# Token lists of an expert stage made on chip, expert loads queued together, constants loaded in parts

## The chip, the cores and the metric

The kernel runs on one core of one Trainium2 chip, as one launch. The metric is the device time of that launch in microseconds. Three runs of the kernel before gave 1326.61, 1328.22 and 1329.43 us; the median is 1328.22.

The names of the engines in the profile are PE (TensorE, the matrix engine; PEld is its weight load), DVE (VectorE), ACT (ScalarE), POOL (GpSimd) and SP (the sync engine, which only issues DMAs). A name with a q behind it, such as SPq, is an engine's instruction queue.

## The reference

Input x has 8 batches of 256 tokens with 256 features, 2048 tokens in all; a context has 8 x 77 rows. Six sublayers follow each other, each with a residual and a layer norm:

1. `a0`: attention with one softmax over 256 keys, whose q/k weights can be multiplied with each other once;
2. `x0`: cross attention over the context, 16 heads;
3. `f`: a feed-forward layer of width 1024 with fixed-point rounding and a piecewise-linear GELU;
4. `l`: causal linear attention, 8 heads;
5. `x1`: cross attention, 16 heads, masked;
6. `m`: causal attention with a convolution and rotary positions, and then a mixture of four experts.

What the change touches is the experts. For each token

```
h = layernorm(x) * ln2_w + ln2_b
e = argmax(h @ router_w)                     # one of 4 experts
gate, value = split(h @ expert_wv[e])        # 256 -> 2 x 1024
out = layernorm(x + (silu(gate) * value) @ expert_proj[e])   # 1024 -> 256
```

Each token needs only its own expert. All is float32.

## The kernel before

**Two parts.** `part_one` computes everything up to the router's scores. Its steps for all eight batches are written as small functions for each engine; `in_order` sorts them by due times in the table `DUE`, and each engine's program is the sorted list, with semaphores between the engines. It leaves the residual rows and the normalised rows in HBM (`residual_dram`, `h2_dram`, written by SP batch by batch), and the scores in SBUF (`logits`, 128 x 16 x 4, token t*128+p at partition p, column t). `part_two` is a second block of programs, which begins when all engines have ended the first.

**Start of part one.** SP issues all first loads in the order of its program: the f32 constants `cf` (line 1630), the raw q/k weights `raw_qk`, batch 0 of x, the value and projection weights, four small bias columns, the bf16 constants `cb` (line 1638), batches 1 to 7 of x, the context, the masks, and all other weights. `cf` and `cb` share the semaphore `consts_loaded`. TensorE's first step, `setup_turn` (lines 391 to 400), transposes `raw_qk` with the identity that lies in `cf`; it and ScalarE wait for `consts_loaded` to reach 32, so for both. `setup_product` follows (line 406), and after a wait for `a0_loaded` (six DMAs, the columns among them) line 411 multiplies the columns with a constant. VectorE waits for `a0_loaded` before it centres the projection weights (lines 1173 to 1176).

**Part two, routing.** VectorE turns the scores into a one-hot table `oh` (lines 1851 to 1858). TensorE counts with two products of 0/1 matrices, `upper` within a column of 128 tokens and `ones` over it (lines 1760, 1761). VectorE sums the totals over the 16 columns (line 1866, each addition waits for the one before, by `link`), finds how many tiles of 128 rows each expert fills (`ntile`) and where its first tile stands (`base`), and so the row of each token among 19 tiles x 128 rows (`place`, `row`, and as integer `row_i`, line 1879). Tiles are filled by one expert only, so some rows stay empty.

To turn "row of each token" into "token of each row", GpSimd goes through HBM: it fills the table `token_of_row` with the number 2048 for nobody (line 1939), scatters the token numbers with 16 indirect DMAs (line 1943), waits for all, and reads the table back (line 1947). VectorE casts it, TensorE transposes it (line 1764), and VectorE writes `target` and `source` as integers (lines 1890, 1891); `source` signals that gathers may begin.

**Part two, expert loads.** Of the twelve pieces of expert weights (two halves up and one down per expert), five are loaded in part one (lines 1679, 1680). The other seven (1 MB each) are issued at line 1749 by `load_experts`, four on SP and three on ScalarE. Each queue first waits for `cleared`, the end of the filling of the table, and before each further load for the landing of the one before. TensorE waits for all of them, and for `sources`, before the first tile.

**Part two, the tile loop.** For each of 19 tiles GpSimd gathers 128 rows of h (`gather` of `hg`, line 1953) and of the residual (`xg`), TensorE transposes them (line 1773), multiplies with the expert's up weights (line 1786, 16 matmul records), ScalarE applies Silu (line 1828), VectorE multiplies with the other half (line 1901), TensorE transposes the product (line 1779) and multiplies with the down weights (line 1795), and VectorE and GpSimd normalise and scatter the rows to the output (line 1967). TensorE does tile n's up product ahead of tile n-1's down product.

## Time and profile before

| | |
|---|---|
| device time of the profiled execution | 1327.17 us |
| its span, first to last instruction | 1325.3 us |
| mean granted TensorE clock | 0.916 |
| PE busy | 1099.6 us (83%) |
| PEld busy | 770.8 us (58%) |
| DVE busy | 641.6 us (48%) |
| ACT busy | 463.7 us (35%) |
| POOL busy | 136.1 us (10%) |
| DMA, whole span | 38.00 MB, mean 29 GB/s |

Part one goes up to about 1026 us of the span; part two takes the rest. The page cuts the span into 40 slices of 33 us; a digit is the busy share in tenths, and PEclk the granted TensorE clock in tenths of full speed:

```profile
## 2 busy tenths in 40 slices
PE   5997898978878799968887899999985029999995
...
PEclk9998968799998899998997899999996559999998
DMA  7400000000000000000000300000000840111110
```

The first slice, and the 32nd and 33rd, are those in which TensorE works least. A reader should look at busy shares first, then at the slices, and then ask in windows and timelines what the idle engine waited for. Times in a timeline count from the span's start. A DMA's "landing" is the time from the start of its issue until its semaphore shows that all has arrived.

### The profile page before, as it was taken

To read this page: it belongs to the slowest core of one execution; us is meant where nothing else is said; L and a number is where in the kernel's file an instruction comes from. 1 tells how busy PE (TensorE), PEld (TensorE's weight loads), DVE (VectorE), ACT (ScalarE), POOL (GpSimd) and SP (SyncE) were. 2 spreads that over 40 slices of the span, in tenths; PEclk is the share of its full clock that TensorE was granted. 3 is DMA by queue.
4 is the path that set the end of the run, shared out by engine and by line. 5 is a ranking of instruction groups with operands and counts; after the bars stand their busy time and mean duration, and the time that the engine had idled before them with its cause. 6 is when DMAs were issued, how large, how long until landed. Compare 5 with 4: busy or idle time off the path is not lost. (4 is left out here: it accounts for less than half of the span.)

```text
span 1325.3 us, 20746 instructions
## 1 busy us (share of the span) xinstructions
PE 1099.6 (83%) x8561; PEld 770.8 (58%) x8562; DVE 641.6 (48%) x1046; ACT 463.7 (35%) x701; POOL 136.1 (10%) x236
## 2 busy tenths in 40 slices
PE   5997898978878799968887899999985029999995
PEld 4885565657667677745554566666653015666663
DVE  2345222248988633356776557667763102332231
ACT  1332424457666444523444233333332001111110
POOL 0000000000000000010000000000000412333432
PEclk9998968799998899998997899999996559999998
DMA  7400000000000000000000300000000840111110
GB/s 258 115 1 0 1 1 1 1 1 0 0 1 1 0 1 1 1 10 4 6 4 1 159 2 18 17 18 17 18 25 25 137 98 20 31 29 36 36 36 15
DMA packets 29948, 38.00 MB, mean 29 GB/s; under 512 B 9062, under 2 KB 26348, under 8 KB 28845
## 3 DMA queue, kind: packets, MB, share of 16 engines
q1 hardware_dynamic: 24333, 26.59, 7.1%
q0 software_dynamic: 3312, 7.11, 1.9%
q10 hardware_dynamic: 2224, 3.15, 1.2%
q8 instruction: 62, 1.02, 0.3%
q14 instruction: 17, 0.14, 0.0%
HBM read 30.52 MB, written 6.70 MB: 28 GB/s over the span
## 5 line engine op out<-in xcount | busy, mean ns | idle before, releaser
L1786 PE MATMUL ps<-w_up,hT 128*128 x304 | 135.8, 600 | 0.6 <-ACT hT L1819 0.6
L1786 PEld LDWEIGHTS ps<-w_up,hT 128*128 128x128 f32 x304 | 57.1, 193 | 65.9 <-issue 65.8
L1901 DVE TENSOR_TENSOR hid<-ps,silu 128x1024 f32<-128x1024 f32 x19 | 23.3, 1225 | 116.9 <-ACT silu L1828 116.9
L381 PE MATMUL ps<-big,w_up 128*128 128x256 f32 x320 | 76.8, 385 | 0.8 <-ACT big L904 0.8
L381 PE MATMUL ps<-XT,w_up 128*128 128x256 f32 x256 | 64.3, 401 | 12.3 <-ACT big L1000 10.6
L634 PE MATMUL ps<-big,vexp 77*32 77x256 f32 (+2 forms) x1024 | 58.0, 376 | 18.1 <-ACT big L991 9.3
L1795 PE MATMUL ps<-w_down,hidT 128*128 x304 | 70.5, 386 | 2.8 <-DVE hidT L1895 2.8
L1795 PEld LDWEIGHTS ps<-w_down,hidT 128*128 128x128 f32 x304 | 58.9, 194 | 19.1 <-issue 11.7
L660 PE MATMUL ps<-XT,w_up 128*128 128x256 f32 x256 | 64.4, 408 | 6.0 <-ACT rstd L939 5.4
L381 PE MATMUL ps<-oT,w_up 128*128 128x256 f32 x192 | 60.7, 471 | 8.8 <-DVE oT L1345 8.1
L381 PEld LDWEIGHTS ps<-big,w_up 128*128 128x128 f32 x320 | 59.0, 190 | 12.6 <-issue 4.4
L1316 DVE TENSOR_REDUCE mx<-ps 128x8 f32<-128x2048 f32 (+1 forms) x24 | 54.9, 2289 | 21.7 <-PE ps L819 20.8
L1345 DVE TENSOR_TENSOR oT<-ps,rden 128x512 f32<-128x512 f32 x24 | 16.6, 692 | 100.7 <-ACT rden L1016 100.7
L381 PEld LDWEIGHTS ps<-XT,w_up 128*128 128x128 f32 x256 | 49.0, 198 | 25.5 <-issue 19.2
L634 PE MATMUL ps<-big,cf 77*32 77x256 f32 (+2 forms) x1024 | 63.1, 398 | 0.0
L660 PEld LDWEIGHTS ps<-XT,w_up 128*128 128x128 f32 x256 | 52.6, 208 | 17.5 <-issue 6.1
L1828 ACT ACTIVATE silu<-ps 128x1024 f32<-128x1024 f32 x19 | 19.4, 1023 | 121.1 <-PE ps L1786 121.1
L674 PE MATMUL ps<-big,w_up 128*128 128x256 f32 x256 | 60.2, 389 | 0.8 <-DVE big L1391 0.8
L373 PE MATMUL ps<-w_up,big 128*128 128x256 f32 x192 | 50.0, 406 | 12.7 <-DVE big L1252 6.9
L1007 ACT ACTIVATE big<-ps 128x2048 f32<-128x2048 f32 x24 | 45.1, 1879 | 41.9 <-PE ps L847 41.4
L1015 ACT ACTIVATE rden<-ps 128x512 f32<-128x512 f32 x24 | 14.3, 597 | 127.9 <-PE ps L634 127.9
L381 PEld LDWEIGHTS ps<-oT,w_up 128*128 128x128 f32 x192 | 43.5, 235 | 22.7 <-DVE oT L1345 14.0
(248 smaller groups left out, 2063.2 us busy)
## 6 DMA issues: line engine op xcount, KB each, us to landing
w_up<-in_e_up SPq DMA_DIRECT2D x7, 1024.0 KB, 9.0
XT<-in_x SPq DMA_DIRECT2D x8, 256.0 KB, 6.2
w_up<-in_f_w SPq DMA_DIRECT2D x2, 1024.0 KB, 8.3
residual_rows<-big SPq DMA_DIRECT2D x8, 256.0 KB, 2.1
h_rows<-big SPq DMA_DIRECT2D x8, 256.0 KB, 2.1
w_down<-in_e_down SPq DMA_DIRECT2D x2, 1024.0 KB, 14.4
w_down<-in_e_down ACTq DMA_DIRECT2D x2, 1024.0 KB, 10.8
w_up<-in_e_up ACTq DMA_DIRECT2D x1, 1024.0 KB, 25.6
```

Of the source, the lines that this page charges most:

```text
L373: last = pe.matmul(dst[:, tt, :], lhs[:, kt, tt * P:tt * P + P], rhs[:, kt, :], start=kt == 0, stop=kt == KT - 1)
L381: last = pe.matmul(dst[:, m, :], weight[:, kt, m * P:m * P + P], rhs[:, kt, :], start=kt == 0, stop=kt == KT - 1)
L634: last = pe.matmul(ps[j][32 * g:32 * g + 32, o + first:o + S], lhs, p, start=i == 0, stop=i == len(todo) - 1)
L660: last = pe.matmul(ps[j][:, S * m:S * m + S], wt["f_w1"][:, kt, P * m:P * m + P], XT[:, b, kt, :], start=kt == 0, stop=kt == KT - 1)
L674: last = pe.matmul(bank(j, e)[:, 0:S], wt["f_w2"][:, m, e * P:e * P + P], hidden[:, m, :], start=m == 0, stop=m == FF0 // P - 1)
L1007: act.activation(part(j, 2048 * i, 2048), ps[j][:, :], ACT.Exp, scale=HD ** -0.5)\
L1316: dve.tensor_reduce(dst, src, AX, ALU.max).then_inc(sem(f"m_max{i}"), 1)
L1345: dve.tensor_tensor(oT[j][:, :], bank(j, 0), rden[j][:, :], ALU.mult).then_inc(sem("att_oT"), 1)
L1786: mm = pe.matmul(ps[0][:, 512 * c:512 * c + 512], hT[:, kt, :], w_up[:, kt, bass.ds(e * (2 * FFE) + 512 * c, 512)], start=kt == 0, stop=kt ...
L1795: mm = pe.matmul(ps[1][:, 1536:1536 + D], hidT[:, P * m:P * m + P], w_down[:, m, bass.ds(e * D, D)], start=m == 0, stop=m == FFE // P - 1)
L1828: act.activation(silu[:, :], ps[0][:, 0:FFE], ACT.Silu).then_inc(sem("silu"), 1)
L1901: dve.tensor_tensor(hid[:, :], ps[0][:, FFE:2 * FFE], silu[:, :], ALU.mult).then_inc(sem("expert_hidden"), 1)
```

## The change

Three things change.

**Token lists on chip.** The HBM table, its filling, the 16 scatters and the read-back are gone. VectorE sums the one-hot table over the columns before the products (`seen`, four doubling rounds of a copy and an addition), so that a third small product adds the columns' totals in PSUM and the 16 linked additions go. From `row` it makes `beyond` (row at or past each tile's edge), `tile_of` and `in_tile`, and from these 0/1 matrices `hits` (token by row in tile, bf16) and two tables `ids` (token's tile, with its number within the column plus one, and with its column's number). 16 products of `hits` and `ids` sum up in PSUM to the token of each row. Where nobody is, the sum is 0; `source` becomes 0 there (it was 2047) and `target` 2048. `target` has a signal of its own, which GpSimd waits for between its first two gathers.

**Expert loads.** `load_experts` issues all its loads one after the other, without waiting for `cleared` or for the load before. ScalarE loads the Silu table first thing in part two.

**Constants in parts.** `cf` is reordered and cut: the first 384 columns (identity, mean, ones) come first and signal `first_loaded`; the rest comes after batch 1 of x and signals `consts_loaded`; `cb` comes after all of x and counts with the masks. Waits for `consts_loaded` are added where the rest is first used: TensorE's `prep_ctx`, ScalarE's first layer norm, VectorE's `mask_rows`, GpSimd's first `cross_kz`.

The diff, cut to its core:

```diff
-for _n, _w in (("ident", P), ("allow", P), ("upper", P), ("ones", P), ("mean", P), ("block", P), ("onesexp", 64),
+for _n, _w in (("ident", P), ("mean", P), ("ones", P), ("allow", P), ("upper", P), ("block", P), ("onesexp", 64),
...
+CF_FIRST = 3 * P
...
             def setup_turn(b):
-                pe.wait_ge(sem("consts_loaded"), 32)
+                pe.wait_ge(sem("first_loaded"), 16)
                 pe.wait_ge(sem("a0_raw_loaded"), 16)
...
             act.preload_act_table_set(EXP_SET)
-            act.wait_ge(sem("consts_loaded"), 32)
+            act.wait_ge(sem("first_loaded"), 16)
...
+                    if s == "a0" and b == 0:
+                        act.wait_ge(sem("consts_loaded"), 16)
...
-            sp.dma_start(cf[:, :], a["cf"]).then_inc(sem("consts_loaded"), 16)
+            sp.dma_start(cf[:, 0:CF_FIRST], a["cf"][:, 0:CF_FIRST]).then_inc(sem("first_loaded"), 16)
             sp.dma_start(raw_qk, matrix(a["a0_qkv"][:, 0:2 * D])).then_inc(sem("a0_raw_loaded"), 16)
             load_x(0)
...
-            sp.dma_start(cb[:, :], a["cb"]).then_inc(sem("consts_loaded"), 16)
-            for b in range(1, B):
+            load_x(1)
+            sp.dma_start(cf[:, CF_FIRST:], a["cf"][:, CF_FIRST:]).then_inc(sem("consts_loaded"), 16)
+            for b in range(2, B):
                 load_x(b)
+            sp.dma_start(cb[:, :], a["cb"]).then_inc(sem("masks_loaded"), 16)
...
     def load_experts(engine, loads, signal):
-
-        engine.wait_ge(sem("cleared"), 16)
-        for i, (dst, src) in enumerate(loads):
-            if i:
-                engine.wait_ge(sem(signal), 16 * i)
+        for dst, src in loads:
             engine.dma_start(dst, src).then_inc(sem(signal), 16)
...
         pe.wait_ge(sem("one_expert"), 1)
-        flat = oh[:, :, :].rearrange("p t e -> p (t e)")
-        pe.matmul(ps[0][:, 0:NT * E], const("upper"), flat, start=True, stop=True)
-        pe.matmul(ps[1][:, 0:NT * E], const("ones"), flat, start=True, stop=True).then_inc(sem("counts"), 1)
+        pe.matmul(ps[0][:, 0:NT * E], const("upper"), flat, start=True, stop=False)
+        pe.wait_ge(sem("seen"), 1)
+        pe.matmul(ps[0][:, 0:NT * E], const("ones"), seen[0][:, 0:NT, :].rearrange("p t e -> p (t e)"),
+                  start=False, stop=True)
+        pe.matmul(ps[1][:, 0:E], const("ones"), seen[0][:, NT, :], start=True, stop=True).then_inc(sem("counts"), 1)
+
+        pe.wait_ge(sem("ids"), 1)
+        for t in range(NT):
+            if t % 4 == 0:
+                pe.wait_ge(sem("hits"), t // 4 + 1)
+            last = pe.matmul(ps[1][:, 512:512 + 2 * TILES], hits[:, t, :], ids[:, t, :, :].rearrange("p a k -> p (a k)"),
+                             start=t == 0, stop=t == NT - 1)
+        last.then_inc(sem("tokens"), 1)
         pe.wait_ge(sem("rows_known"), 1)
-        pe.wait_ge(sem("tokens_float"), 1)
-        pe.transpose(ps[0][:, 0:TILES], tokens[:, :], ident[0:TILES, 0:TILES]).then_inc(sem("tokens_by_tile"), 1)
...
     def _(act):
+        act.preload_act_table_set("silu_and_others")
         load_experts(act, [down_of[1], up_of[2], down_of[3]], "experts_act")
...
+        link(dve.tensor_copy(seen[0][:, 1:NT + 1, :], oh[:, :, :]))
+        for i, step in enumerate((1, 2, 4, 8)):
+            src, dst = seen[i % 2], seen[1 - i % 2]
+            dve.tensor_copy(dst[:, 0:step + 1, :], src[:, 0:step + 1, :])
+            last = dve.tensor_tensor(dst[:, step + 1:NT + 1, :], src[:, step + 1:NT + 1, :], src[:, 1:NT + 1 - step, :],
+                                     ALU.add)
...
-        for t in range(NT):
-            link(dve.tensor_tensor(before[:, t + 1, :], tot[:, t, :], before[:, t, :], ALU.add))
...
-        dve.tensor_copy(row_i[:, :], row[:, :]).then_inc(sem("row_of_token"), 1)
+        link(dve.tensor_tensor(beyond[:, :, :], row[:, :].unsqueeze(2).broadcast_to([P, NT, TILES + 1]),
+                               const("edge").unsqueeze(1).broadcast_to([P, NT, TILES + 1]), ALU.is_ge))
+        link(dve.tensor_reduce(tile_of[:, :], beyond[:, :, 1:TILES + 1], AX, ALU.add))
+        link(dve.scalar_tensor_tensor(out=in_tile[:, :], in0=tile_of[:, :], scalar=-float(P), in1=row[:, :],
+                                      op0=ALU.mult, op1=ALU.add))
+        for i in range(4):
+            g = slice(4 * i, 4 * i + 4)
+            dve.tensor_tensor(hits[:, g, :], in_tile[:, g].unsqueeze(2).broadcast_to([P, 4, P]),
+                              const("iota").unsqueeze(1).broadcast_to([P, 4, P]), ALU.is_equal).then_inc(sem("hits"), 1)
+            if i == 0:
+                link(dve.tensor_tensor(mine[:, :, :], beyond[:, :, 0:TILES], beyond[:, :, 1:TILES + 1], ALU.subtract))
+                dve.tensor_scalar(ids[:, :, 0, :], mine[:, :, :], const("nth"), None, ALU.mult)
+                dve.tensor_tensor(ids[:, :, 1, :], mine[:, :, :],
+                                  const("iota")[:, 0:NT].unsqueeze(2).broadcast_to([P, NT, TILES]), ALU.mult)\
+                    .then_inc(sem("ids"), 1)
...
+        dve.wait_ge(sem("tokens"), 1)
+        link(dve.tensor_copy(token[:, :], ps[1][:, 512:512 + TILES]))
+        link(dve.scalar_tensor_tensor(out=token[:, :], in0=ps[1][:, 512 + TILES:512 + 2 * TILES], scalar=float(P),
+                                      in1=token[:, :], op0=ALU.mult, op1=ALU.add))
+        dve.tensor_scalar(source[:, :], token[:, :], -1.0, 0.0, ALU.add, ALU.max).then_inc(sem("sources"), 1)
+        link(dve.tensor_scalar(nobody[:, :], token[:, :], 0.0, float(N + 1), ALU.is_equal, ALU.mult))
+        dve.scalar_tensor_tensor(out=target[:, :], in0=token[:, :], scalar=-1.0, in1=nobody[:, :], op0=ALU.add,
+                                 op1=ALU.add).then_inc(sem("targets"), 1)
...
-        pool.dma_start(token_dram.rearrange("(p t) o -> p (t o)", p=P), nobody[:, :]).then_inc(sem("cleared"), 16)
-        pool.wait_ge(sem("cleared"), 16)
-        pool.wait_ge(sem("row_of_token"), 1)
-        for t in range(NT):
-            pool.indirect_dma_start(out=token_dram, out_offset=bass.IndirectOffsetOnAxis(ap=row_i[:, t:t + 1], axis=0),
-                                    in_=token_i[:, t:t + 1], in_offset=None, bounds_check=ROWS - 1,
-                                    oob_is_err=True).then_inc(sem("tokens_written"), 16)
-        pool.wait_ge(sem("tokens_written"), 16 * NT)
-        pool.dma_start(tokens_i[:, :], token_dram.rearrange("(t p) o -> t (p o)", p=P)).then_inc(sem("tokens_read"), 16)
         pool.wait_ge(sem("sources"), 1)
...
         gather(hg, h2_dram, idx_h, slice(0, 1), "h_gathered", "h_index", 1)
+        pool.wait_ge(sem("targets"), 1)
         gather(xg, residual_dram, idx_x, slice(0, 1), "x_gathered", "x_index", 1)
```

## Rows read from the trace of the kernel before

**Rows 1.** Windows of the late part: us, busy time per engine, clock, DMA share, GB/s.

```profile
1035.00:1078.00 43.00, 0.00 (x0) 0.00 (x0) 0.91 (x5) 0.00 (x0) 16.40 (x17) 0.50 0.86 136
1078.00:1097.00 19.00, 11.26 (x29) 5.36 (x29) 1.70 (x4) 2.96 (x4) 5.02 (x8) 0.72 0.09 26
...
1142.00:1280.00 138.00, 137.77 (x511) 86.15 (x512) 40.22 (x73) 24.37 (x37) 54.99 (x96) 1.00 0.11 33
```

**Rows 2.** Chain of waits, 1055 to 1084: start us, us, what.

```profile
1055.46 15.94 DMA token_of_row<-token_i,row_i
...
1071.68 6.51 DMA tokens_i<-token_of_row
...
1080.22 2.93 DMA hg<-h_rows,idx_h
...
1083.29 0.68 PE ps L1773 x2
```

**Rows 3.** Timeline of the routing: start us, us, engine line op out<-in xcount.

```profile
1026.61 0.22 DVE L1851 TENSOR_REDUCE top<-logits 128x16 f32<-128x64 f32 x1 [0.58 <-PEq L217]
...
1028.22 0.18 DVE L1858 COPY oh<-free 128x16 f32<-128x16 f32 x1
...
1028.46 0.69 PE L1760 MATMUL ps<-oh,cf 128*128 128x64 f32 x2 [10.27 <-DVE oh L1858]
...
1029.02 0.37 SPq L1749 DMA_DIRECT2D w_down<-in_e_down  x1
...
1029.68 3.10 DVE L1866 TENSOR_TENSOR before<-ps,before 128x4 f32<-128x4 f32 x16 [1.20 <-PE ps L1761]
1032.82 0.23 DVE L1867 TENSOR_TENSOR fills<-before,cf 128x64 f32<-128x64 f32 x1
...
1034.94 0.17 DVE L1879 CAST row_i<-row 128x16 int32<-128x16 f32 x1
...
1079.21 0.19 POOL L1951 COPY idx_h<-source 128x1 int32<-128x1 int32 x1 [6.91 <-DVE source L1891]
```

**Rows 4.** Timeline and landing time of the last expert load.

```profile
1071.58 0.34 SPq L1749 DMA_DIRECT2D w_up<-in_e_up  x1
...
DMA to landing us min/median/max: 7.2/7.2/7.2
```

**Rows 5.** Timeline of the start, columns as in rows 3.

```profile
1.18 0.42 SPq L1631 DMA_DIRECT2D big<-in_a_qkv  x1
...
5.62 0.43 SPq L1638 DMA_DIRECT2D cb<-in_cb  x1
...
11.63 0.69 DVE L1173 TENSOR_REDUCE cols<-w_up 128x2 f32<-128x512 f32 x1 [8.63 <-DMA cols<-in_x_b]
...
13.14 1.97 PE L398 MATMUL ps<-cf,big 128*128 128x128 f32 x8 [13.14 <-DMA cb<-in_cb]
...
19.86 1.13 PE L411 MATMUL ps<-cols,cf 128*128 128x1 f32 x8
...
38.86 0.47 ACT L937 ACTIVATE rstd<-ps,cf 128x256 f32<-128x256 f32 x1
```

**Rows 6.** Timeline, a VectorE operation of 512 elements.

```profile
851.85 0.69 DVE L1345 TENSOR_TENSOR oT<-ps,rden 128x512 f32<-128x512 f32 x1 [5.11 <-ACT rden L1016]
```

**Rows 7.** Windows with full DMA queues, columns as in rows 1.

```profile
745.00:749.00 4.00, 4.00 (x20) 3.42 (x18) 2.08 (x3) 1.40 (x3) 0.00 (x0) 1.00 1.01 428
...
1032.00:1034.00 2.00, 0.00 (x0) 0.00 (x0) 1.65 (x10) 0.00 (x0) 0.00 (x0) 0.50 1.04 362
```

**Rows 8.** Line 1749, its first two loads: landing times.

```profile
DMA to landing us min/median/max: 8.1/8.5/8.9
```

**Rows 9.** DMA issues by line: KB each, us to landing.

```profile
big<-in_a_qkv SPq DMA_DIRECT2D x1, 512.0 KB, 5.1
```

**Rows 10.** Line 1943, the 16 scatters: landing times.

```profile
DMA to landing us min/median/max: 9.5/14.8/17.5
```

**Rows 11.** Line 1786, the up products: count, ns min/median/max.

```profile
L1786 PE MATMUL ps<-w_up,hT x304: 592/592/1215, 1084.5 to 1298.9; 128*128 x152
```

More of the change, by code:

```diff
@@ L212, in decoder @@
         part_one(nc, a, sb, sem, ps, const, ident, cf, w_up, logits, residual_dram, h2_dram)
-        part_two(nc, a, ctx, sb, sem, ps, w_up, const, ident, logits, residual_dram, h2_dram, token_dram, out)
+        part_two(nc, a, ctx, sb, sem, ps, w_up, const, ident, logits, residual_dram, h2_dram, out)
 def part_one(nc, a, sb0, sem, ps, const, ident, cf, w_up, logits, residual_dram, h2_dram):
@@ L1693, in _, with part_two @@
                 step(b)
-def part_two(nc, a, ctx, sb, sem, ps, w_up, const, ident, logits, residual_dram, h2_dram, token_dram, out):
+def part_two(nc, a, ctx, sb, sem, ps, w_up, const, ident, logits, residual_dram, h2_dram, out):
     w_down = sb("w_down", [P, FFE // P, E * D])
@@ L1700, in part_two @@
     free = sb("free", [P, NT])
-    before = sb("before", [P, NT + 1, E])
+    seen = [sb(f"seen{i}", [P, NT + 1, E]) for i in range(2)]
     fills = sb("fills", [P, E, NT])
@@ L1706, in part_two @@
     row = sb("row", [P, NT])
-    row_i = sb("row_i", [P, NT], I32)
-    token_i = sb("token_i", [P, NT], I32)
-    nobody = sb("nobody", [P, TILES], I32)
+    beyond = sb("beyond", [P, NT, TILES + 1])
+    tile_of = sb("tile_of", [P, NT])
+    in_tile = sb("in_tile", [P, NT])
+    hits = sb("hits", [P, NT, P], BF16)
+    mine = sb("mine", [P, NT, TILES])
+    ids = sb("ids", [P, NT, 2, TILES], BF16)
     expert = sb("expert", [P, TILES])
     expert_i = sb("expert_i", [P, TILES], I32)
-    tokens_i = sb("tokens_i", [TILES, P], I32)
-    tokens = sb("tokens", [TILES, P])
+    token = sb("token_of_row", [P, TILES])
+    nobody = sb("nobody", [P, TILES])
     target = sb("target", [P, TILES], I32)
@@ L1847, in link @@
             dve.wait_ge(sem("routing_chain"), done["n"])
-        dve.memset(nobody[:, :], N).then_inc(sem("ids"), 1)
+        dve.memset(seen[0][:, 0, :], 0.0)
         link(dve.tensor_reduce(top[:, :], logits[:, :, :], AX, ALU.max))
@@ L1858, in _ @@
         dve.tensor_copy(oh[:, :, E - 1], free[:, :]).then_inc(sem("one_expert"), 1)
-        dve.tensor_copy(token_i[:, :], const("token"))
-        dve.memset(before[:, 0, :], 0.0)
-        link(dve.memset(base[:, :], 0.0))
+        dve.wait_ge(sem("one_expert"), 1)
+        dve.memset(base[:, :], 0.0)
+        link(dve.tensor_copy(seen[0][:, 1:NT + 1, :], oh[:, :, :]))
[4 more added lines that the diff above has]
+                                     ALU.add)
+            if step < 8:
+                link(last)
+        last.then_inc(sem("seen"), 1)
         dve.wait_ge(sem("counts"), 1)
-        tot = ps[1][:, 0:NT * E].rearrange("p (t e) -> p t e", e=E)
-        for t in range(NT):
-            link(dve.tensor_tensor(before[:, t + 1, :], tot[:, t, :], before[:, t, :], ALU.add))
-        link(dve.tensor_tensor(fills[:, :, :], before[:, NT, :].unsqueeze(2).broadcast_to([P, E, NT]),
+        link(dve.tensor_tensor(fills[:, :, :], ps[1][:, 0:E].unsqueeze(2).broadcast_to([P, E, NT]),
                                const("kth").unsqueeze(1).broadcast_to([P, E, NT]), ALU.is_gt))
```

25 lines of the change are left out of this document (12 added, 13 removed).

## The prediction

> **What bounds the kernel now.** I read the busy shares first (TensorE 83%, no other engine over half), so time can be won only where TensorE stands still. The slices and then the windows show where: two places stand out, the first 13 us and a hole of more than 50 us between the two parts of the program. In the hole [rows 1] TensorE has no instruction from 1035 to 1078, its clock is granted at 0.50 (1.2 GHz of 2.4), and the DMA engines are busy at a share of 0.86 but move only 136 GB/s. Once the tile loop runs (1142 to 1280) TensorE is busy 137.77 of 138 us, and nothing of that loop changes.
>
> The chain of waits says what fills the hole [rows 2]: after 16 scatters of token numbers to HBM comes 15.94 us for the last of them to land, 6.51 us to read the table back, then the first gather of hidden rows (1080.22, 2.93 us), and TensorE's first transposes at 1083.29. The timeline shows what stands ahead [rows 3]: the one-hot table is ready at 1028.40, 16 linked additions of 0.195 us run from 1029.68, `row_i` is made at 1034.94, and the scatters follow. The expert loads start only at 1029.02, since they wait for the clearing of the table, and then one at a time per queue. The last one, issued at 1071.58, lands 7.2 us later [rows 4], at 1078.8. So two things end within 5 us of each other, the gather and the weights. Taking away one alone would win little; the change takes away both.
>
> At the start [rows 5] TensorE's first transposes run at 13.14. Their inputs are the identity and `raw_qk`, but they wait for `cb`, issued at 5.62, which shares the semaphore of `cf`. Vector engine's work there starts at 11.63, when the last of the small columns lands.
>
> **The chain without HBM.** All times are on the trace's own scale, as if part one ended where it does now. One-hot at 1028.40 as before. Then a copy (0.25 us with its hand-over) and four rounds of a copy and an addition. The priced operations of this size are 0.20 to 0.23 us, a round some 0.45, so `seen` is ready at 1028.40 + 0.25 + 4 x 0.45 = 1030.5. Two small products more: the two of before took from 1028.46 to 1029.68 with the hand-over [rows 3], so 1.2 us: 1031.7. That is where the kernel before stands at 1032.82 (`fills`), 1.1 us later, since its 16 additions are gone. From `fills` to `row_i` it takes 1034.94 - 1032.82 = 2.1 us, of which one 0.26 us operation goes: `row` at 1033.55.
>
> New behind it are wide operations. 64 elements cost 0.23 us [rows 3], 512 elements 0.69 [rows 6]; by the straight line 304 to 320 elements cost about 0.48. `beyond`, its reduction and `in_tile` come to 0.5 + 0.5 + 0.25 = 1.25; the four `hits` of 512 elements to 4 x 0.7 = 2.8; `mine` and two `ids` to 3 x 0.5 = 1.5: 1039.1. The unchanged tile-to-expert operations are 1.0: 1040.1. TensorE's last four small products run beside that. Two linked operations and `source`: 0.7. So `source` stands at about 1040.8. From `idx_h` to the gather's issue it took 1080.22 - 1079.21 = 1.0 and 2.93 to land [rows 2, 3], which makes 1045 on idle DMA engines. Bounds of the chain: `hits` in bf16 could go at half price (1.4 less), all wide operations at 0.69 would add 1.2, and its last four products exposed, at 0.35 each (half of the 0.69 that the two passes of one take [rows 3]), would add 1.4. So 1043.5 to 1047.8, against 1083.29.
>
> **The weights.** All seven loads of 1.05 MB (7.34 MB) are now queued as soon as part two begins, at 1026.6 [rows 3] on the sync queue and about 1.3 us later on the scalar queue, behind its table load. Nearest rows: while the first two `w_down` loads ran alone, the engines moved 362 GB/s; with five `w_up` loads queued together, 428 GB/s [rows 7]. Four `w_down` loads: 4.19 / 0.362 = 11.6 us. Three `w_up`: 3.15 / 0.428 = 7.3. The first pair took 8.9 us for 2.1 MB [rows 8], 3.1 more than its rate says, which is start and landing and is paid once. 1026.6 + 3.1 + 18.9 = 1048.6. Lower end: everything at 428 and 2 us fixed, 1045.7. Upper end: the average of the first pair, 2.1 MB in 8.9 us, for all of it, 31.1 us: 1057.7. I take 1048.6, as both rate rows are from stretches of full queues, which this will be.
>
> TensorE waits for the weights ahead of the gathered rows, so the later decides: the weights, by 3.6 us over the chain. The routing chain is off the path, and its new wide operations cost nothing; without that cover they would cost their 5.5 us. The gather, issued at 1042, lands among the last loads. The sum here: 1083.29 - 1048.6 = 34.7, less 0.7 for a gather slightly late behind the loads: **34.0 us**, with bounds of 25.6 and 36 (the chain's 1047.8 closes the lower end of the time).
>
> On the DMA rate the Trainium skill speaks too (DMA: Bandwidth & Descriptors, "Anatomy of one DMA"): about 2.0 us plus the bytes over 436 GB/s. An estimate by that page would be 18.8 us for the 7.34 MB and weights at 1045.4, so that the gather would be last instead; the row with 1 KB pieces at 362 GB/s is slower than that, and I go by the row.
>
> What doesn't change: the first 16 products of the loop run partly at the low clock, before and after, since TensorE is idle ahead of them in both. The scalar engine's early Silu table takes away a table load that stood beside those products: nothing. The wait for `targets` stands on GpSimd between the two first gathers; `target` is ready three operations after `source`, while GpSimd still issues the first gather: nothing. Empty rows now read row 0 instead of row 2047: nothing.
>
> **The start.** 384 columns of `cf` replace its 703 KB: 0.51 MB less ahead of `raw_qk`. `raw_qk` was issued at 1.18 and landed 5.1 us later, at 6.3 [rows 5, 9]; at 362 GB/s the missing bytes are worth 1.4 us: 4.9. So TensorE starts at 4.9 instead of 13.14, 8.2 us earlier. Next it needs `a0_loaded` before line 411, which ran at 19.86 and now would run at 11.6; the columns were in at 11.63 and get 0.51 MB less ahead, about 10.2. That holds. The vector engine's centring (11.63 to 13.2 before) moves with it, and its result is wanted later still. Batch 1's input takes the place of `cb` in the queue and is wanted a whole batch's first half after batch 0's; batches 2 to 7 are queued as before. The rest of `cf` is first wanted at 38.86 - 8 = 31 [rows 5], `cb` only in the attention stages behind the eight batches. The waits added stand there, with their loads long in. All queues hold the same bytes in total. I take **8.0 us**. Ends: 6.8 if the landing of `raw_qk` doesn't get faster, and 8.5. Part one behind it is TensorE work and hand-overs; no load is late in it, so the gain is passed on whole. I allow 2 us either way for stretches in which the granted clock is below 1.
>
> **Sum.** 34.0 + 8.0 = 42.0. The profiled execution took 1327.17 us with a span of 1325.3, so 1.87 us lie around it. 1327.17 - 42.0 = 1285.2; the median of the runs stands 1.05 above the profiled one (1328.22), so **1286.2 us**. Its own range, from the narrower bounds: 1281 to 1293.
>
> **Rivals.**
> A. The gather starves. The scatters, small DMAs of GpSimd beside the weight loads, landed after 9.5 to 17.5 us instead of the 2.93 of a quiet gather [rows 2, 10]. If the first gather, issued at 1042, takes 17.5, TensorE starts at 1059.5: 23.8 + 8.0 = 31.8 won, 1296.4. Against it: the loads end at 1048.6, after which the engines are free, and those scatters also queued behind each other. A rule of the Trainium skill speaks to it (DMA: Bandwidth & Descriptors, "Queues, rings and completion order"): an engine goes round the queues that have work, a packet from each in turn. By that the gather, 8 rows per engine, would get its turns among two other queues and be in before the loads end, so that this rival would fall.
> B. The queues in effect still run a load at a time. Three pairs at 8.9 us and a last one at 7.2 [rows 4, 8] are 33.9: weights at 1060.5, 22.8 + 8.0 = 30.8 won, 1297.4. For it: the pair already filled the engines at times (362 GB/s). Against it: five loads on one queue ran at 428.
> C. The slow rate of the hole was the loads' own and not the scatters' doing. At 136 GB/s [rows 1] 7.34 MB take 54 us: weights at 1080.6, 2.7 + 8.0 = 10.7 won, 1317.5. Against it: 362 GB/s before the first scatter.
> D. The start gains nothing, as the columns or a table hold it: 34.0 alone, 1294.2. Against it: no other releaser than `cb` stands at 13.14.
> E. Slower: TensorE, after another pattern of idle time, is held at its low clock in the tile loop. A product of 512 columns takes 0.592 us at full clock and up to 1.215 [rows 11]. A tile at the low clock costs 11.4 us more than its 11.4 now, so from 4 of 19 tiles on the gain of 42 is gone; all 19 would make 1286 + 217 = 1503. Against it: after 48 idle us at 0.50 the clock was back at 1.00 within the first tile (window 1078 to 1097 at 0.72, the loop at 1.00).
>
> **Chances.** Forecast 68%, A 10%, B 12%, C 4%, D 3%, E 3%. The range 1281 to 1298 holds the forecast, A, B and D nearly whole and leaves out C, E and some tails. A difference of 0.2% (2.7 us) is about what a measurement of this kernel can tell from none. Faster by more: all but E and a remnant, 0.96; within: 0.01; slower: 0.03.
>
> **What would show it.** In the trace after: first transposes of TensorE at about 5, released by `raw_qk`, not by `cb`; line 411 without a wait for the columns; part one's end (logits) 8 us earlier. No scatter of `token_of_row` and no table read; seven loads issued within 3 us of part two's start and the last landing 22 us later at over 350 GB/s; `source` some 14 us after part two's start (1040.8 against 1026.6), and the first loop transposes released by a weight load. If they are released by the gather, A is at work or the weights were faster than priced; if loads land at even distances of 8 to 9 us in pairs, B. The prediction is wrong if the distance from part two's start to the loop's first transpose isn't 22 us (56.7 before), or if the time from that transpose to the end changes from its 242 us.

## The result and the profile after

The changed kernel took 1284.72 us, the median of four runs (1279.39 to 1289.45), against 1327.78 for the kernel before (1326.61 to 1329.43, four runs). The ratio is 0.9681, with a 95% interval of 0.9642 to 0.9719: about 43 us faster. The prediction had 1286.2 and a range of 1281 to 1298. The profiled execution took 1283.70 us.

The page of the kernel after: its span, TensorE's busy time, and the slices of TensorE, granted clock and DMA:

```profile
span 1281.9 us, 20750 instructions
...
PE 1100.2 (86%) x8578; PEld 771.7 (60%) x8579; DVE 645.0 (50%) x1047; ACT 464.0 (36%) x701; POOL 119.5 (9%) x218
...
PE   7997898978887899987887879999997449999995
...
PEclk9998978798998899998998799999998669999998
DMA  9300000000000000000000030000000250101110
```

TensorE's busy time is what it was (1100.2 against 1099.6 us). What went is idle time: the first slice rose from 5 to 7 tenths, and the 32nd and 33rd read 4 and 4 instead of 0 and 2.

**The start.** Timeline of the kernel after, first 13 us:

```profile
5.31 1.94 PE L401 MATMUL ps<-cf,big 128*128 128x128 f32 x8 [5.31 <-DMA big<-in_a_qkv]
...
8.28 0.69 DVE L1179 TENSOR_REDUCE cols<-w_up 128x2 f32<-128x512 f32 x1 [5.28 <-DMA cols<-in_x_b]
...
12.00 1.00 PE L414 MATMUL ps<-cols,cf 128*128 128x1 f32 x8
```

This answers to [rows 5]. TensorE's first transposes run at 5.31 instead of 13.14, released by `raw_qk` and not by `cb`: 7.8 us earlier. The columns are in at 8.3, ahead of the products that need them (12.0).

**Part two.** Timeline from the start of part two to the first transposes of the tile loop:

```profile
1018.46 0.22 DVE L1871 TENSOR_REDUCE top<-logits 128x16 f32<-128x64 f32 x1 [0.58 <-PEq L220]
...
1030.89 0.18 DVE L1929 TENSOR_SCALAR source<-token_of_row 128x19 int32<-128x19 f32 x1
...
1032.19 1.25 POOL L1984 DMA_INDIRECT hg<-h_rows,idx_h  x1 [0.87 <-POOL idx_h L1982]
...
1042.08 0.66 PE L1793 MATMUL ps<-cf,hg 128*128 128x128 f32 x2 [12.05 <-DMA w_down<-in_e_down]
```

It answers to [rows 3]. Part two starts at 1018.46 (before 1026.61), `source` is ready 12.6 us later, and the transposes run 23.6 us behind the start instead of 56.7. Who released them stands in the chain of waits of the same stretch:

```profile
1018.40 0.48 ACT L1835
...
1018.91 0.66 ACTq L1759
...
1019.60 22.24 DMA w_down<-in_e_down
...
1042.08 0.67 PE ps L1793 x2
...
1043.30 2.07 PE ps L1806 x2
```

The last `w_down` piece was issued at 1019.60 and was 22.24 us on its way. The three long links of [rows 2], last scatter, read-back and gather, are gone, and one load stands in their place. The gather landed earlier; the landing times of the gathers' line (min, median, max) show it, the 7.0 being the first one, issued at 1032.19:

```profile
DMA to landing us min/median/max: 2.7/2.9/7.0
```

So the rows were in at 1039.2 and the weights at 1041.8. The windows of the loads (columns as in [rows 1]) show full queues:

```profile
1018.00:1020.00 2.00, 0.00 (x0) 0.00 (x0) 1.33 (x8) 1.28 (x1) 0.00 (x0) 0.50 0.25 25
...
1022.00:1026.00 4.00, 0.84 (x4) 0.75 (x4) 2.75 (x12) 0.00 (x0) 0.00 (x0) 0.50 1.08 377
1026.00:1030.00 4.00, 1.21 (x16) 0.78 (x16) 3.93 (x9) 0.00 (x0) 0.00 (x0) 0.50 1.05 401
1030.00:1034.00 4.00, 0.02 (x1) 0.00 (x0) 1.19 (x8) 0.00 (x0) 1.63 (x3) 0.50 1.02 370
1034.00:1038.00 4.00, 0.00 (x0) 0.00 (x0) 0.00 (x0) 0.00 (x0) 1.05 (x1) 0.50 1.10 381
...
1040.00:1042.00 2.00, 0.00 (x0) 0.00 (x0) 0.00 (x0) 0.00 (x0) 0.00 (x0) 0.50 0.16 53
```

For the table below the same five marks were read from every trace: A, TensorE's first transposes; B, the start of part two (first reduction of the scores); C, the first transposes of the tile loop; D, the issue of the last output scatter; and the span's end. All in us.

| kernel | A | A to B | B to C | C to D | D to end | span |
|---|---|---|---|---|---|---|
| before | 13.1 | 1013.5 | 56.7 | 232.8 | 9.2 | 1325.3 |
| after | 5.3 | 1013.2 | 23.6 | 232.4 | 7.4 | 1281.9 |
| one_constants | 5.1 | 1016.4 | 53.1 | 233.0 | 8.8 | 1316.5 |
| u_lists_hbm | 4.8 | 1014.0 | 44.2 | 232.5 | 8.9 | 1304.3 |
| u_loads_chained | 5.0 | 1015.7 | 25.7 | 235.4 | 7.4 | 1289.2 |
| up_first | 5.3 | 1024.4 | 20.2 | 232.5 | 7.4 | 1289.8 |
| down_late | 4.9 | 1019.6 | 16.9 | 232.4 | 7.4 | 1281.2 |
| best | 5.1 | 1019.4 | 16.5 | 233.9 | 7.3 | 1282.1 |
| loads_after_gather | 5.1 | 1013.5 | 39.3 | 233.1 | 7.4 | 1298.4 |
| scatter_dead | 5.0 | 1013.9 | 27.4 | 243.0 | 9.0 | 1298.3 |
| after_again | 4.9 | 1009.0 | 23.2 | 233.1 | 7.4 | 1277.6 |
| best_again | 5.0 | 1013.4 | 16.5 | 232.6 | 7.3 | 1274.8 |
| cf_whole | 6.5 | 1018.9 | 23.2 | 232.8 | 7.4 | 1288.8 |

The 43.4 us between the first two spans are 7.8 (A) + 0.3 (A to B) + 33.1 (B to C) + 0.4 (C to D) + 1.8 (end).

### The profile page after: what moved, and what is told of

The parts are those of the page before. It is cut to its first block and busy times, and to the rows that moved or that the text cites. A ratio compares the mean times of both kernels' runs of the same rounds, so it can differ in the third digit from the quotient of the medians.

```text
span 1281.9 us, 20750 instructions
## 1 busy us (share of the span) xinstructions
PE 1100.2 (86%) x8578; PEld 771.7 (60%) x8579; DVE 645.0 (50%) x1047; ACT 464.0 (36%) x701; POOL 119.5 (9%) x218
## 5 line engine op out<-in xcount | busy, mean ns | idle before, releaser
L384 PEld LDWEIGHTS ps<-big,w_up 128*128 128x128 f32 x320 | 59.0, 190 | 12.6 <-issue 4.4
```

What stands on the lines that cost most here:

```text
L384: last = pe.matmul(dst[:, m, :], weight[:, kt, m * P:m * P + P], rhs[:, kt, :], start=kt == 0, stop=kt == KT - 1)
```

## The experiments

The differences between kernels are read in columns A, B to C and D to end, which repeat to half a microsecond between kernels that share the code of the kernel after (B to C is 23.6, 23.2 and 23.2 in the three with its part two). With the scatters among chained loads B to C repeats less well: 56.7 us in the kernel before and 53.1 in one_constants, with the same part two. So 3 to 4 us in a comparison with the 56.7 are not told from chance. Column A to B is anything from 1009.0 to 1024.4, though the code there is nearly the same in all; more of that below.

**one_constants: the constants alone.** The kernel before with the start of the change: `cf` in two parts, `cb` behind x, and the added waits.

```diff
-            sp.dma_start(cf[:, :], a["cf"]).then_inc(sem("consts_loaded"), 16)
+            sp.dma_start(cf[:, 0:CF_FIRST], a["cf"][:, 0:CF_FIRST]).then_inc(sem("first_loaded"), 16)
...
-            sp.dma_start(cb[:, :], a["cb"]).then_inc(sem("consts_loaded"), 16)
```

> The kernel before with nothing but the constants in parts. Theory: the start's gain of about 8 us is independent of the rest and is passed on whole: first transposes of TensorE at 5.3 us instead of 13.1, part two starts 8.1 us earlier and keeps its 56.7 us to the loop's first transposes: 1319.8 us. Rival: the early start shifts the stretches with a clock below 1, and part of the 8 us is given back before part two, so that more than 35 of the 43 us came from part two: 1322 to 1324 us.

Measured: 1318.0 us (12 runs, 1312.05 to 1321.94) against 1325.84 for the kernel before beside it (17 runs); ratio 0.9943 (0.9923 to 0.9963). That is 7.8 us in the medians and 8.1 at A (13.14 against 5.05), as the theory has it; by the interval of the ratio the gain is 4.9 to 10.2 us. In the one trace the parts don't add up so simply: A to B is 3.0 us longer than before, so that part two starts only 5.1 us earlier, and B to C is 3.5 us shorter. The medians speak against the rival's gain of 4 to 6 us, but its upper end isn't out, and a part of 2 us given back wouldn't show.

**cf_whole: which part of the start.** `cf` in one piece at the head, `cb` late.

```diff
-            sp.dma_start(cf[:, 0:CF_FIRST], a["cf"][:, 0:CF_FIRST]).then_inc(sem("first_loaded"), 16)
+            sp.dma_start(cf[:, :], a["cf"]).then_inc(sem("first_loaded"), 16)
```

> The kernel after with cf loaded whole, in one piece, at the head of the queue; cb stays behind x. It parts the start's 7.8 us in two. By the bytes: raw_qk lands 5.1 us after its issue as in the kernel before, TensorE's first transposes run at 6.3 us instead of 5.3: the wait for cb was worth 6.8 us, the cut of cf 1.0. Rival: raw_qk lands at 5.3 anyway and the cut of cf is worth nothing.

Timeline of cf_whole, the first transposes:

```profile
6.50 1.94 PE L401 MATMUL ps<-cf,big 128*128 128x128 f32 x8 [6.50 <-DMA big<-in_a_qkv]
```

They run at 6.50; `raw_qk` landed after 5.2 us, against 4.0 in the kernel after. So of 7.8 us at A, 6.6 came from not waiting for `cb` and 1.2 from cutting `cf` (1.2 to 1.7 by the other traces with A at 4.8 to 5.3), close to the 1.4 that the prediction took for the 0.51 MB. The single run took 1290.7 us. Its span is 6.9 us longer than that of the kernel after; 1.2 are these, and 5.7 stand in column A to B.

**u_loads_chained: on-chip lists, loads one at a time.**

```diff
-        for dst, src in loads:
-            engine.dma_start(dst, src).then_inc(sem(signal), 16)
+        for i, (dst, src) in enumerate(loads):
+            if i:
+                engine.wait_ge(sem(signal), 16 * i)
+            engine.dma_start(dst, src).then_inc(sem(signal), 16)
```

> The kernel after, but in part two each queue again waits for the landing of one expert load before it issues the next (not for any table). All the rest is as in the kernel after, whose first transposes of the tile loop stand 23.6 us behind the start of part two. Theory Q (queueing all loads together gives about 10 us of the gain, as the chain of single loads leaves the engines idle between landings): three pairs at 8.9 us and a last one at 7.2 us make 33.9, so the transposes stand 34 to 35 us behind the start, about 11 us more, and the time is about 1295.5 us. Rival S (one load per queue fills the engines anyway, and the loads were slow before only because of the scatters): the seven loads end after some 25 us, the time is 1285 to 1287 us.

Measured: 1287.65 us (six runs, 1282.63 to 1298.60), ratio 0.9724 (0.9687 to 0.9761). Timeline of its loads and of the loop's first transposes:

```profile
1020.65 0.37 SPq L1761 DMA_DIRECT2D w_down<-in_e_down  x1
...
1029.01 0.35 SPq L1761 DMA_DIRECT2D w_up<-in_e_up  x1
...
1029.90 0.35 ACTq L1761 DMA_DIRECT2D w_up<-in_e_up  x1
...
1033.81 0.37 SPq L1761 DMA_DIRECT2D w_down<-in_e_down  x1
...
1036.33 0.39 ACTq L1761 DMA_DIRECT2D w_down<-in_e_down  x1
...
1039.91 0.34 SPq L1761 DMA_DIRECT2D w_up<-in_e_up  x1
...
1046.43 0.66 PE L1795 MATMUL ps<-cf,hg 128*128 128x128 f32 x2 [14.15 <-DMA w_up<-in_e_up]
```

Theory Q missed, and S holds. After the first pair (8.4 and 9.2 us) a load of the same megabyte is in after 4.8 to 7.3 us, and the transposes run 25.7 us behind part two's start, only 2.1 later than with all loads queued. One load per queue nearly fills the engines, as long as no scatters are among them. In the kernel before the same loads took up to 25.6 us each, and the last landed 52 us after part two's start. Column C to D is 3.0 us longer than in the kernel after: the granted clock is 0.74 in the first 13.6 us from C on and 0.89 in the next 15, against 0.84 and 1.00 there.

**u_lists_hbm: loads queued at once, lists through HBM.** The kernel before with the constants in parts, the Silu table loaded first thing, and the loads queued:

```diff
-        engine.wait_ge(sem("cleared"), 16)
-        for i, (dst, src) in enumerate(loads):
-            if i:
-                engine.wait_ge(sem(signal), 16 * i)
+        for dst, src in loads:
             engine.dma_start(dst, src).then_inc(sem(signal), 16)
```

> The kernel before with the constants in parts and all expert loads queued at once, but the token lists still made through HBM (clearing, 16 scatters, read-back). Before, the first transposes stood 56.7 us behind the start of part two. Theory O (the scatters' landing is slow of its own accord, since 2048 writes of 4 bytes are slow on any queue): the last scatter lands 15 us after its issue as before, the transposes stand about 57 us behind the start, and only the 8 us of the start are won: 1320 us. Rival L (the scatters were slow because of the weight loads beside them): the loads are over after 23 us, the scatters issued until 30 us then land in 3 us, the read-back takes 2.5, and the transposes stand about 40 us behind the start: 1303 us.

Measured: 1308.42 us (six runs, 1301.86 to 1316.87), ratio 0.9883 (0.9844 to 0.9923). Chain of waits of u_lists_hbm, its links from the last scatter on:

```profile
1047.62 7.78 DMA token_of_row<-token_i,row_i
...
1055.69 2.16 DMA tokens_i<-token_of_row
...
1059.87 2.98 DMA hg<-h_rows,idx_h
...
1062.98 0.67 PE ps L1780 x2
```

Beside [rows 2] every link but the gather is shorter: the last scatter lands in 7.78 us instead of 15.94, and the read-back takes 2.16 instead of 6.51. The transposes run 44.2 us behind the start, nearer L (40) than O (57). So the scatters were slow in good part because of the loads beside them. But L's other half missed: the loads weren't over after 23 us. The piece that landed last, and the landing times of the seven loads:

```profile
1019.93 0.52 ACTq L1756 DMA_DIRECT2D w_down<-in_e_down  x1
...
DMA to landing us min/median/max: 8.0/21.5/32.3
```

The 32.3 us are that piece's. It was in 33.4 us behind part two's start, where the same queued loads need 23.4 without scatters: the 16 scatters cost them 10 us. The last weights thus came in while the last scatter (issued 1047.62) was still on its way. What scatters take beside no loads is read from the next run.

**scatter_dead: the 16 scatters added to the kernel after,** into a table that nobody reads, on GpSimd behind the first two gathers.

```diff
         gather(xg, residual_dram, idx_x, slice(0, 1), "x_gathered", "x_index", 1)
+        pool.wait_ge(sem("row_of_token"), 1)
+        for t in range(NT):
+            pool.indirect_dma_start(out=token_dram, ...).then_inc(sem("tokens_written"), 16)
+        pool.wait_ge(sem("tokens_written"), 16 * NT)
```

> The kernel after with the 16 scatters of the kernel before added on GpSimd behind its first two gathers, about 16 us after part two's start, into a table that nobody reads; the token list is still made on chip. It asks two things. First, whether the scatters slow the loads: theory C says that the loads, some 17 of their 23.4 us done, end several us later and the transposes stand at 27 us or more; the rival is 23.6 us, unchanged. Second, the time from the last output scatter to the end of the span, 9.2 us in the kernel before and 7.4 in the kernel after, which no step of the prediction held: if it belongs to the 16 scatters it is 8.8 to 9.2 again, if it belongs to something else of the change it is 7.4.

Timeline of scatter_dead, the first added scatter and the loop's first transposes:

```profile
1036.44 1.05 POOL L2012 DMA_INDIRECT token_table<-token_i,row_i  x1 [0.30 <-issue]
...
1046.32 0.66 PE L1796 MATMUL ps<-cf,hg 128*128 128x128 f32 x2 [15.65 <-DMA w_down<-in_e_down]
```

The scatters start 17.5 us behind part two's start, when most of the weights are in, and the transposes, which wait for the weights, still run 3.8 us later (27.4 against 23.6). The run's theory C holds (it isn't rival C of the prediction): the disturbance goes both ways. The scatters issued after the weights were in, from 1046.8 on, still took 6.4 to 7.8 us each, twice a quiet gather's 3, while five or six of them were on their way together; what one alone would take no run shows. And the last output scatter stands 9.0 us ahead of the end of the span again. So 1.4 to 1.8 us at the very end belong to the scatters, some 240 us after the last of them. What happens there no record of the profile shows. C to D is 243.0 us, as GpSimd's second gather had to wait for the added work. The single run took 1300.26 us.

**up_first: the order of the loads.** Up pieces first; down pieces are waited for inside the loop, before the first down product.

```diff
-        pe.wait_ge(sem("experts_sp"), 64)
-        pe.wait_ge(sem("experts_act"), 48)
+        pe.wait_ge(sem("experts_up"), 48)
...
             up(n, expert_of(bass.ds(t, 1)))
+            pe.wait_ge(sem("experts_down"), 64)
             down(prev, expert_of(bass.ds(t - 1, 1)))
```

> The kernel after with the seven loads in another order: the three up pieces first on both queues, then the four down pieces; TensorE waits for the up pieces ahead of the first tile, and for the down pieces only inside the loop, before the first down product. In the kernel after the gather of the first rows took 7.0 us to land and was in 20.9 us after part two's start, 2.7 us ahead of the weights (23.4). Theory G (once the weights no longer decide, the gather does, and it stays slow beside the loads): the transposes stand 21 us behind the start, 2.6 us earlier, and the time is about 1282 us. Rival F (the gather is in earlier as fewer bytes are ahead of it): 17 to 18 us, 1279 us. Rival N (the small pieces of the down loads hold the gather up for longer, until all loads are in): 23.6 us, no gain, 1284.7 us.

Timeline of up_first, from the index to the transposes:

```profile
1042.34 0.19 POOL L1984 COPY idx_h<-source 128x1 int32<-128x1 int32 x1 [19.02 <-DVE source L1931]
...
1043.40 1.25 POOL L1986 DMA_INDIRECT hg<-h_rows,idx_h  x1 [0.88 <-POOL idx_h L1984]
...
1049.90 0.66 PE L1793 MATMUL ps<-cf,hg 128*128 128x128 f32 x2 [8.67 <-DMA hg<-h_rows,idx_h]
```

Theory G: now the gather releases TensorE, 20.2 us behind the start. It landed 6.4 us after its issue, still slow. The median, 1284.25 us (six runs), doesn't show the 3.4 us: its executions scatter from 1280.1 to 1291.8, and the profiled one lost 11 us in part one.

**down_late: no loads beside the gather.** The down pieces wait, all on the sync queue, for the first gather.

```diff
+        sp.wait_ge(sem("h_gathered"), 16)
+        load_experts(sp, down_of, "experts_down")
```

> As up_first (up pieces first, down pieces waited for only inside the loop), and the four down pieces are held back, all on the sync queue, until the first gather has landed. In up_first the gather took 6.5 us to land among the down pieces and the transposes stood 20.2 us behind part two's start. Theory G (the gather is slow only for the loads beside it): the three up pieces are in 11 to 12 us after the start, the gather issued at 13.7 lands in 2.9, the transposes stand 16.8 us behind the start, 3.4 earlier than in up_first and 6.8 earlier than in the kernel after; the down pieces are in by 31 us, ahead of their first product at about 38. The time is 1278 us. Rival H (the gather's landing is slow for another reason, as the engines' first indirect DMA, or since h_rows was just written): 20 us as in up_first. Rival D (the down pieces come too late, or hold up the second gather): the transposes stand at 16.8, but from them to the last scatter it takes more than the 232.4 us of the kernel after.

Timeline of down_late, the gather, the loads behind it, the transposes:

```profile
1038.24 1.25 POOL L1986 DMA_INDIRECT hg<-h_rows,idx_h  x1 [0.88 <-POOL idx_h L1984]
...
1041.29 6.26 SPq L1759 DMA_DIRECT2D w_down<-in_e_down  x4
...
1041.40 0.66 PE L1794 MATMUL ps<-cf,hg 128*128 128x128 f32 x2 [5.34 <-DMA hg<-h_rows,idx_h]
```

The gather issued at 1038.24 lets the held loads go at 1041.29, 3.05 us later: theory G, and H is out. B to C is 16.9 where 16.8 was expected. D is out too: C to D is 232.4. The second gather, among the down pieces, took 8.0 us, but TensorE was busy with the first up product until just then (1051.1). The median was 1283.04 us (six runs).

**best: the tile-to-expert operations behind `source`.** As down_late, with these four operations of VectorE moved behind `target`.

> As down_late, and the four VectorE operations that find each tile's expert stand behind source and target instead of ahead of them. Theory G: the routing chain is now what decides, so their 0.9 us come off whole: source 11.7 us behind part two's start instead of 12.6, transposes 15.9 instead of 16.8, 1277 us. Rival: the up pieces decide at 16 us or later, and nothing is won.

Timeline of best, `source` and the transposes:

```profile
1036.44 0.18 DVE L1926 TENSOR_SCALAR source<-token_of_row 128x19 int32<-128x19 f32 x1
...
1040.90 0.66 PE L1794 MATMUL ps<-cf,hg 128*128 128x128 f32 x2 [4.92 <-DMA hg<-h_rows,idx_h]
```

`source` is ready 12.2 us behind the start instead of 12.6, and the transposes run at 16.5. That is 0.4 us instead of 0.9: in the kernel after the four operations (1029.58 to 1030.57) stood in part beside the last products, which ended at 1030.03. Without them VectorE's first copy waits for the products, which the timeline of best shows with 0.41 us. Measured: 1281.57 us (six runs, 1276.37 to 1283.94), ratio 0.9654 (0.9610 to 0.9699).

**loads_after_gather: the cover taken away.** All seven loads wait for the first gather.

```diff
     def load_experts(engine, loads, signal):
+        engine.wait_ge(sem("h_gathered"), 16)
```

> The kernel after, but all seven loads are held until the first gather has landed. It shows the routing chain and the gather on idle DMA engines, and what the loads' cover is worth. The routing chain doesn't touch the DMA engines, so source stands 12.6 us behind part two's start as before. Theory G: the gather lands in 2.9 us instead of 7.0, 16.7 us behind the start; then come the 23.4 us of the loads: transposes at 40, 1301 us. Rival H: the gather again takes 7 us and the transposes stand at 44.

Timeline of loads_after_gather: gather, first load, transposes.

```profile
1032.34 1.25 POOL L1985 DMA_INDIRECT hg<-h_rows,idx_h  x1 [0.88 <-POOL idx_h L1983]
...
1035.42 0.37 SPq L1760 DMA_DIRECT2D w_down<-in_e_down  x1
...
1057.85 0.66 PE L1794 MATMUL ps<-cf,hg 128*128 128x128 f32 x2 [27.68 <-DMA w_down<-in_e_down]
```

`source` keeps its 12.6 us and the gather lands in 3.1: routing and first gather take 16.8 us on idle engines. The loads then take 22.4, and the transposes stand at 39.3. It took 1300.13 us in a single run. In the kernel after, where both run at the same time, the transposes stand at 23.6, so the overlap is worth 15.7 us.

**after_again and best_again: the two in the same rounds.**

> The kernel after, unchanged, beside best on the same chip, to compare the two in the same rounds and for a second trace of it. In four traces of kernels with the same part one, it took between 1013.2 and 1024.4 us from TensorE's first transposes to part two's start, while part two repeated to a few tenths. Theory: the scatter of the times is part one's and comes with the granted clock; part two again has transposes 23.6 us behind its start, 232.4 us from there to the last scatter and 7.4 us of end. The median is 1283 to 1287 us.

> The kernel best again, beside the kernel after. Its part two has the transposes 16.5 us behind the start against 23.6. Theory: the 7 us pass to the end whole, and the median lies 6 to 8 us below that of after_again, so at about 1278 us. Rival: something gives them back, as the first up products at a lower clock (9.54 us in best against 8.63) or part one, and the medians differ by 3 us or less, as the single medians so far do (1281.6 against 1284.7).

Measured: 1283.92 us for after_again (six runs, 1279.38 to 1291.39; ratio to before 0.9709, 0.9672 to 0.9747) and 1276.64 for best_again (six runs, 1272.46 to 1288.27; ratio 0.9655, 0.9610 to 0.9699). The 7.3 us between the medians are near the 6.7 (23.2 - 16.5) of B to C, as the theory has it. But the intervals of the two ratios overlap, so the medians don't show it by themselves; the better witness is the traces, in which B to C is 6.7 and 7.1 us shorter in the two pairs. In best 1.5 us of it were given back in C to D (233.9), 0.9 of them in the first up products (9.54 us instead of 8.63); in best_again these took 8.77.

**What scatters in part one.** In after_again's six executions the time goes with the mean granted clock: 0.929 at spans of 1277.6 and 1277.3, 0.921 and 0.923 at 1287.9 and 1289.5. One place can be seen in the records, the first products behind the start. The same eight products of batch 0 in the kernel after,

```profile
14.29 1.97 PE L384 MATMUL ps<-big,w_up 128*128 128x256 f32 x8 [0.78 <-ACT big L908]
```

and in up_first, with the eight that follow them:

```profile
15.39 3.75 PE L384 MATMUL ps<-big,w_up 128*128 128x256 f32 x8 [0.78 <-ACT big L908]
...
19.83 3.70 PE L376 MATMUL ps<-big 128*128 128x256 f32 x8 [0.69 <-ACT big L913]
```

1.97 us against 3.75 for the same work, so a product of 256 columns at half speed. In the windows there the granted clock reads 1.00 in both traces; only the durations tell. Batch 1 begins 8.5 us after batch 0 in the kernel before and in nine traces with the early start, and 12.4 (up_first), 10.7 (best) and 13.1 us (cf_whole) in three. Two of the traces are of one kernel, best with 10.7 and best_again with 8.5, so it isn't the code. The eight products of `setup_product` just before (line 409 in the kernel after), of the same size, take 3.4 to 3.8 us in every trace: all executions begin slow, and differ in when the change comes. That explains 4 of up_first's 11 us; where the rest lies is open, and why the change comes earlier or later is open too.

## Why the prediction was right, and where it was not

**The start: right.** 8.2 us at the first transposes and 8.0 passed on; measured 7.8 and 8.1. The parts are 6.6 and 1.2 (cf_whole), and one_constants alone gives 7.8 us in the medians. No load was late behind it; the columns were even in at 8.3 us, not at 10.2. That part two starts 8.1 us earlier in this pair of traces is closer than the forecast could know, as column A to B alone differs by up to 15 us between traces.

**The weights decide, 22.0 us behind part two's start: right in kind, 1.4 us short.** They were in at 23.4, and TensorE moved at 23.6. The rates that [rows 7] gave, 362 and 428 GB/s, were met as 370 to 401. What was mis-sized is mostly the fixed part, 3.1 us: the engines moved 25 GB/s in the window up to 1020 and 53 in the last one. At some 381 GB/s, the mean of the full windows, the 7.34 MB take 19.3 us, which leaves 4.1. The 0.7 us set aside for a late gather weren't needed, so that the stretch came out only 0.9 us short. Two slips hurt nothing: ScalarE's first load was issued 0.02 us behind the sync engine's (1018.42 and 1018.40) and not 1.3 us, beside its table load; and the upper bound of the gain, 36, took the slow end of the routing chain (1047.8) for the earliest time, where the weights' own lower end, 1045.7, gives 37.6. The Trainium skill's fit for one DMA on GpSimd's path (DMA: Bandwidth & Descriptors, "Anatomy of one DMA"), about 2 us plus bytes over 436 GB/s, had given an estimate of 18.8 for the seven loads together; the trace doesn't agree, with 23.4. Even by that sum (1045.4) the weights would have come last, behind the chain's 1045, and not the gather, as the prediction says there.

**The routing chain: too dear by 1.6 us, off the path.** `source` took 12.6 us instead of 14.2. The wide operations cost what the line between [rows 3] and [rows 6] said (0.49 for 320 elements, 0.47 for 304). A doubling round cost 0.33 instead of 0.45, as its copy and its addition overlap, and three `hits` took 1.89.

**The gather: 2.6 us ahead of the weights, but slow.** It took 7.0 us, between the 2.93 of the forecast and the 17.5 of rival A. A's mechanism is real (loads_after_gather and down_late: 3.1 and 3.05 us without loads), its price was too small to decide. The Trainium skill's rule (DMA: Bandwidth & Descriptors, "Queues, rings and completion order") that an engine serves its queues in turn, a packet from each, had the gather in before the loads end, and the trace agrees, with 1039.2 against 1041.8.

**Rival B fell** (all queued, the weights were in at 23.4; chained, TensorE moved at 25.7, not at 34), **C fell** (the loads run at 370 to 401 GB/s), D too (7.8 us at A), and E: C to D is 232.4 us against 232.8.

**One sentence missed.** "Taking away one alone would win little; the change takes away both." It took the two ends, gather and weights, 5 us apart, for independent. They weren't. With the lists on chip and the loads still chained, B to C falls from 56.7 to 25.7: 31.0 of the 33.1 us. With the loads queued and the lists in HBM it falls to 44.2: 12.5 us. Measured from one_constants' 53.1, with the same part two as the kernel before, they are 27.4 and 8.9 us. Each slowed the other down, the loads the scatters (15.94 us for the last one in the kernel before, 7.78 in u_lists_hbm, and 9.5 to 17.5 against 6.4 to 7.8 us for those of scatter_dead without loads) and the scatters the loads (up to 25.6 against 4.8 to 7.3 us for a chained one; all queued, 33.4 against 23.4 us until the last was in). By the forecast's reasoning the lists alone would have won the 4.5 us by which the gather stood behind the weights, 26.5 less than they did. The sum came out because the change takes both away; in this the forecast was lucky, as it needed no price for either one. (The chained loads of this experiment also start with part two and not behind the clearing; 2.4 of the 31.0 us at most are that.)

**One term was not held at all:** 1.8 us at the end of the span. It is shown by the last link of the chain of waits of the kernel before, with a span of 1325.3,

```profile
1316.13 1.12 POOL out_rows L1967
```

and of the kernel after, with a span of 1281.9:

```profile
1274.48 1.13 POOL out_rows L1998
```

The last output scatter starts 9.2 and 7.4 us ahead of the end. The sum of the forecast was 42.0, and the two traces lie 43.4 apart. This term of 1.8 makes up for the 0.9 that B to C gave less, which is luck; without it the traces would lie 41.6 apart.

## What to carry to other kernels

When two waits end close together in a stretch with busy DMA engines, look at how many bytes the engines move before calling them independent: a busy share of 0.86 at 136 GB/s, beside 362 GB/s a moment before, was here the sign that small transfers and large ones were in each other's way, and removing the small ones sped up the large ones. Then order the loads by first use and keep them from the one small transfer that TensorE waits for: up pieces first, down pieces behind the first gather, and four operations moved behind the list made the wait before the loop another 6.7 to 7.1 us shorter (the median fell from 1283.92 to 1276.64 us, with overlapping intervals).

## What the hardware showed that I had not expected

The 16 small scatters (2048 writes of 4 bytes) cost 1.4 to 1.8 us at the very end of the span, some 240 us after they had landed (9.2, 8.8, 8.9 and 9.0 us with them, 7.3 to 7.4 in nine traces without). They also hold up 7.34 MB of loads queued beside them by 10 us (33.4 against 23.4). An indirect gather of 128 rows takes 3 us on idle DMA engines and 6.4 to 8.2 beside megabyte loads (7.0 in the kernel after, 6.4 in up_first, 8.0 and 8.2 for the second gathers of down_late and best). And TensorE can run its first products at half speed while the record of the granted clock reads 1.00: 1.97 or 3.75 us for the same eight, in two executions of one kernel (best_again and best). It makes up 2 to 5 us of column A to B in three traces; that it has a part in the 12 us between the runs of after_again isn't shown.
